# Attention and gated FFN on eight cores: first chunks' keys ahead of their values, transposes and statistics moved, and a last tile split in two

**Profile.** The page is one execution under the profiler, slowest core; times in us unless marked ns, Lnnn a source line. Parts: engine busy times, 40 slices in busy tenths (PEclk is TensorE's granted clock), DMA queues, the critical chain, the costliest instruction groups (busy, mean ns, idle before and its releaser), DMA issues.

```text
span 1311.4 us, 14730 instructions; the slowest of 8 cores (1304.0 to 1311.4 us)
## 1 busy us (share of the span) xinstructions
PE 1262.5 (96%) x5980; PEld 581.7 (44%) x6100; DVE 336.3 (26%) x535; ACT 167.3 (13%) x247; POOL 74.2 (6%) x142
## 2 busy tenths in 40 slices
PE   5799999989999999999999999999999999999997
PEld 2344444454444444444444444444444444444443
DVE  0024343666776011101110111011100031040435
ACT  0110002214556110111011101110110000000000
POOL 3100000000000000001000000000000000000000
PEclk9999999999999999999999999999999999999999
DMA  9899989642964444354983443433403446464544
GB/s 142 129 228 230 231 249 202 222 179 104 217 209 147 86 87 86 64 96 74 164 147 65 76 85 65 86 75 66 94 2 106 73 78 145 73 145 79 99 135 192
DMA packets 34321, 165.01 MB, mean 126 GB/s; under 512 B 4048, under 2 KB 4176, under 8 KB 20944
## 3 DMA queue, kind: packets, MB, share of 16 engines
q0 software_dynamic: 19872, 94.38, 42.1%
q1 hardware_dynamic: 14384, 69.69, 14.8%
HBM read 241.65 MB, written 16.78 MB: 197 GB/s over the span
## 4 chain that ended last, share of the span: by engine, by line
PE 91%; DMA 4%; DVE 2%; issue 2%; POOL 1%; ACT 0%; DVEq 0%; ACTq 0%; POOLq 0%
PE pb L695 46%; PE pb L870 23%; PE pb L307 7%; PE pb L302 5%; DMA wk<-wkd 3%; PE pb L578 2%; PE pb L511 2%; PE pb L620 1%; PE pb L353 1%; PE pb L371 1%; DMA xch<-xT 1%; PE pb L517 1%; PE pb L461 1%; PE pb L557 0%; DVE y L624 0%
## 5 line engine op out<-in xcount | busy, mean ns | idle before, releaser
L695 PE MATMUL pb<-x1T,gu 128*128 128x512 bf16 x2758 | 605.7, 379 | 3.2
L695 PEld LDWEIGHTS pb<-x1T,gu 128*128 128x128 bf16 x2816 | 275.3, 98 | 331.4 <-issue 0.3
L870 PE MATMUL pb<-dT,hT 128*128 128x512 bf16 x1380 | 302.7, 379 | 1.9 <-DVE hT L713 0.4
L870 PEld LDWEIGHTS pb<-dT,hT 128*128 128x128 bf16 x1408 | 137.7, 98 | 166.8 <-issue 0.9
L713 DVE SCALAR_TENSOR_TENSOR hT<-pb,usc,sil 128x512 bf16<-128x512 f32 x88 | 66.0, 750 | 515.7 <-PE pb L695 515.7
L707 ACT ACTIVATE sil<-pb,gsc 128x512 f32<-128x512 f32 x88 | 60.5, 687 | 513.0 <-PE pb L695 512.9
L307 PE MATMUL pb<-wv,xch 128*128 128x512 bf16 x501 | 114.7, 383 | 0.6
L302 PE MATMUL pb<-xch,wk 128*128 128x512 bf16 x377 | 88.4, 391 | 22.1 <-DMA xch<-xT 21.6
L891 DVE SCALAR_TENSOR_TENSOR y<-pb,dsb 128x512 f32<-128x512 f32 x32 | 22.1, 691 | 217.1 <-PE pb L870 216.9
L307 PEld LDWEIGHTS pb<-wv,xch 128*128 128x128 bf16 x512 | 50.3, 99 | 61.2 <-issue 3.3
L302 PEld LDWEIGHTS pb<-xch,wk 128*128 128x128 bf16 x384 | 37.9, 100 | 70.4 <-issue 28.9
(11 more groups left out here) (89 smaller groups left out, 434.0 us busy)
## 6 DMA issues: line engine op xcount, KB each, us to landing
gu<-gud POOLq DMA_DIRECT2D x46, 1024.0 KB, 8.4
dT<-dnd POOLq DMA_DIRECT2D x44, 512.0 KB, 5.0
stg<-wqd SPq DMA_DIRECT2D x16, 1024.0 KB, 15.3
stg<-prd SPq DMA_DIRECT2D x16, 1024.0 KB, 6.1
xch<-xT POOLq DMA_DIRECT2D x30, 512.0 KB, 16.8
y<-xq SPq DMA_DIRECT2D x8, 1024.0 KB, 7.1
x1fd<-y SPq DMA_DIRECT2D x8, 1024.0 KB, 6.5
x1r<-x1fd SPq DMA_DIRECT2D x4, 2048.0 KB, 14.9
```

Of the source, the lines that this page charges most:

```text
L695: tm = P.pe(lambda e, ct=ct: e.matmul(bank[bk][:], gu[s][:, w, ct, :], x1T[tch][:, ct, :], start=(ct == 0), stop=(ct == CT - 1)), [tg, bf[ ...
L870: return P.pe(lambda e: e.matmul(bank[tt][:], hT[tt // 4][:, it, (tt % 4) * 128:(tt % 4 + 1) * 128], dT[s % 8][:, it % 4, :], start=(it == ...
```

**Starting point.**

| what | value |
|---|---|
| median of 3 runs | 1315.15 us |
| profiled execution: time, span | 1313.23 us, 1311.4 us |
| PE busy | 1262.5 us (96%) |
| idle of PE before L302 (keys), of it ended by xch transfers | 22.1 us, 21.6 us |
| PE busy in 0 to 20, 20 to 40, 40 to 60, 60 to 80 us | 8.87, 14.39, 14.90, 19.89 us |
| PE busy in 220 to 260, 260 to 300, 300 to 340 us | 38.02, 36.09, 37.13 us |
| casting queue (q0): moved, share of 16 engines' span | 94.38 MB, 42.1% |
| hardware queue (q1): moved, share | 69.69 MB, 14.8% |
| query bias broadcast (1024 KB) issued at | 66.03 us |
| mean weight load in L870 | 98 ns |

**Task.**

```
Q = x @ WQ.T + bQ                      # x (2, 4096, 2048), 16 heads of 128
K = x @ WK.T + bK ; V = x @ WV.T + bV  # 4 groups of 128, tiled 4 times over the heads
scores = Q @ K.T over all 2048 columns, causal       # one score matrix, not one per head
attn = softmax(scores) / sqrt(128)
x = layernorm(x + (attn @ V) @ proj)
h = silu((x @ gate_w.T) * gate_s) * ((x @ up_w.T) * up_s)   # 5632 wide
x = layernorm(x + (h @ down_w.T) * down_s)
```

**Patch.** At the start the order of transfers becomes weights of K with chunk 0, chunk 1, weights of V, chunk 2, and the products K0, K1, V0, V1; x has a third buffer, which lies where the folded `proj` comes later. The first one to three transposes of tiles 3 to 0 (`turn_ahead`) are issued ahead of a value group; the first fold of `proj` is issued ahead of the first of these groups; the two halves of the key bias are made before the attention part; scores of tiles 6 and 7 take chunks below 6 first. `bn_stats` leaves `project` and is issued later (`stats`). In the last pass the last tile runs its matmuls from 16 to 43 for 384 columns, then for the other 128 into bank 0, which are scaled and added apart; its norm is cut in two pieces of 640 columns on VectorE and two of 384 on ScalarE, each engine's stores on its own queue.

```diff
+    xch = [sb("xch%d" % i, [CT, 512], BF16, kb) for i, kb in enumerate((32, 48, 128))]
+    XB = [0, 1, 2, 1, 0, 1, 0, 1]
...
     for p, (lo, hi) in enumerate(zip(cuts0, cuts0[1:])):
         load_piece(wk, wkd, lo, hi, "wk%d" % p, t_wk)
         load_piece(xch[0], xT[0], lo, hi, "xa%d" % p, t_x[0])
-        load_piece(wv, wvd, lo, hi, "wv%d" % p, t_wv)
-    load_x(1, [t_wk[14]])
+    load_x(1, [t_wk[8]])
+    for p in range(4):
+        load_piece(wv, wvd, 4 * p, 4 * p + 4, "wv%d" % p, t_wv, [t_x[0][15]])
+    load_x(2, [t_wv[7]])
...
-    kv_first()
-    stage_wq(1, t_x[1][15])
+    k_outer(0, cuts0, 0)
+    k_outer(1, [0, 4, 8, 12, 16], 4)
+    v_outer(0, 0)
+    stage_wq(1, t_wv[15])
...
-        if j < 5:
-            load_x(j + 1, [t_kv[j - 1], t_own[j - 1]])
+        if 1 < j < 5:
+            u = (None, None, 1, 0, 3)[j]
+            load_x(j + 1, [t_kv[u], t_own[u]])
...
+    t1 = P.ve(lambda e: e.tensor_copy(bkh[:, :, 0], bkc[:]), [t_c["bkc"]])
+    t_bkh = P.ve(lambda e: e.tensor_sub(bkh[:, :, 1], bkc[:], bkh[:, :, 0]), [t1])
     def query_keys():
-        t1 = P.ve(lambda e: e.tensor_copy(bkh[:, :, 0], bkc[:]), [t_c["bkc"]])
-        t_bkh = P.ve(lambda e: e.tensor_sub(bkh[:, :, 1], bkc[:], bkh[:, :, 0]), [t1])
...
-        for c in range(i, -1, -1):
+        for c in [c for c in range(i, -1, -1) if c < HI] + [c for c in range(i, -1, -1) if c >= HI]:
...
+    def turn_ahead(i):
+        turned[i] = [turn_p(i, c) for c in range(i, max(i - 3, -1), -1)]
...
+    folds_pj(1)
     v_group(6, 0, 0)
     q_turn(5, 5)
-    folds_pj(1)
...
     folds_pj(1)
+    turn_ahead(3)
     v_group(6, 1, 0)
...
         project(lo, 2, 0)
-        values(i, {1: part(lo, 3, 1), i - 1: lambda lo=lo: norm_a(lo),
+        stats(lo, (0, 1, 2))
+        values(i, {1: lambda lo=lo: (project(lo, 3, 1), stats(lo, (3,))), i - 1: lambda lo=lo: norm_a(lo),
...
+            narrow = ch == 3 and tt == NT - 1
+            for lo, hi, bk in [(0, 384, tt), (384, 512, 0)] if narrow else [(0, 512, tt)]:
...
+                    pieces = [(1280, 1664, "scalar"), (0, 640, "vector"), (1664, D, "scalar"),
+                              (640, 1280, "vector")]
```

More of the change, by code:

```diff
@@ L134, in build_program @@
     xown4 = [sb("xown4", [CT, 128], BF16, 192), sb("xown5", [CT, 128], BF16, 196)]
-    xch = [sb("xch0", [CT, 512], BF16, 32), sb("xch1", [CT, 512], BF16, 48)]
+    xch = [sb("xch%d" % i, [CT, 512], BF16, kb) for i, kb in enumerate((32, 48, 128))]
+    XB = [0, 1, 2, 1, 0, 1, 0, 1]
     stg = [sb("stg%d" % i, [4, 512], F32, 168 + 8 * i) for i in range(3)]
@@ L159, in build_program @@
     x1r = sb("x1r", [NT, 512], F32, 184)
+    x1n = sb("x1n", [128], F32, 205.5)
     dsb = [sb("dsb0", [512], F32, 200), sb("dsb1", [512], F32, 202)]
@@ L189, in build_program @@
     rstd = small("rstd", [2])
-    st2 = sb("st2", [NT, 4, 6], F32, 204)
+    st2 = sb("st2", [NT, 5, 6], F32, 204)
     mv2 = sb("mv2", [NT, 2], F32, 205)
@@ L212, in load_x @@
         for p in range(4):
-            load_piece(xch[j % 2], xT[j], 4 * p, 4 * p + 4, "x%d_%d" % (j % 2, p), t_x[j],
+            load_piece(xch[XB[j]], xT[j], 4 * p, 4 * p + 4, "x%d_%d" % (XB[j], p), t_x[j],
                        waits if p == 0 else ())
@@ L302, in mm_k @@
         return P.pe(lambda e: e.matmul(
-            bank[bk][:], wk[:, ct, dq * 128:(dq + 1) * 128], xch[j % 2][:, ct, :],
+            bank[bk][:], wk[:, ct, dq * 128:(dq + 1) * 128], xch[XB[j]][:, ct, :],
             start=(ct == 0), stop=(ct == CT - 1)), waits, inc)
@@ L307, in mm_v @@
         return P.pe(lambda e: e.matmul(
-            bank[bk][:], xch[j % 2][:, ct, sv * 128:(sv + 1) * 128], wv[:, ct, :],
+            bank[bk][:], xch[XB[j]][:, ct, sv * 128:(sv + 1) * 128], wv[:, ct, :],
             start=(ct == 0), stop=(ct == CT - 1)), waits, inc)
@@ L320, in v_group, with k_outer, v_outer @@
         t_kv[j] = tm
[L322 to L328, removed]
     def own_copy(j):
         dst = xown[:, :, j * 128:(j + 1) * 128] if j < 4 else xown4[j - 4][:]
-        t_own[j] = P.ve(lambda e: e.tensor_copy(dst, xch[j % 2][:, :, 0:128]),
+        t_own[j] = P.ve(lambda e: e.tensor_copy(dst, xch[XB[j]][:, :, 0:128]),
                         [t_x[j][ct] for ct in range(CT)])
-    def kv_first():
-        for lo, hi in zip(cuts0, cuts0[1:]):
+    def k_outer(j, cuts, b0):
+        for lo, hi in zip(cuts, cuts[1:]):
             for dq in range(4):
                 for ct in range(lo, hi):
-                    tm = mm_k(0, dq, ct, dq, [t_wk[ct], t_x[0][ct]], ct == CT - 1)
+                    tm = mm_k(j, dq, ct, b0 + dq, [t_wk[ct], t_x[j][ct]], ct == CT - 1)
                 if hi == CT:
-                    evac_k(0, dq, dq, tm)
+                    evac_k(j, dq, b0 + dq, tm)
+    def v_outer(j, b0):
+        for lo in range(0, CT, 4):
             for sv in range(4):
[L343 to L348, removed]
+                for ct in range(lo, lo + 4):
+                    tm = mm_v(j, sv, ct, b0 + sv, [t_wv[ct], bf[b0 + sv] if ct == 0 else None],
+                              ct == CT - 1)
+                if lo + 4 == CT:
+                    evac_v(j, sv, b0 + sv, tm)
+        t_kv[j] = tm
+        own_copy(j)
     def q_batch():
@@ L368, in q_tile @@
     def q_tile(i, bk):
-        src = xown4[i - 4][:] if i < 6 else xch[i % 2][:, :, 0:128]
+        src = xown4[i - 4][:] if i < 6 else xch[XB[i]][:, :, 0:128]
         for ct in range(CT):
@@ L395, in build_program @@
     for j in range(1, HI):
-        if j < 5:
-            load_x(j + 1, [t_kv[j - 1], t_own[j - 1]])
-        if j == 1:
-            k_outer(j)
-        else:
+        if 1 < j < 5:
+            u = (None, None, 1, 0, 3)[j]
+            load_x(j + 1, [t_kv[u], t_own[u]])
+        if j > 1:
             for dq in range(4):
@@ L403, in build_program @@
         tk = t_kT[j][3]
-        for sv in range(4):
-            v_group(j, sv, 4 + sv)
-        own_copy(j)
+        if j == 1:
+            v_outer(1, 4)
+        else:
+            for sv in range(4):
+                v_group(j, sv, 4 + sv)
+            own_copy(j)
         if j == 1:
@@ L483, in build_program @@
     t_stat = [None] * NT
+    t_y = [[None] * 4 for _ in range(NT)]
     t_rec = [None] * NT
@@ L517, in scores @@
                     tm = P.pe(lambda e, c=c, ct=ct, bk=bk: e.matmul(
-                        bank[bk][:], qw[:, ct, (i - HI) * 128:(i - HI + 1) * 128], xch[c % 2][:, ct, :],
+                        bank[bk][:], qw[:, ct, (i - HI) * 128:(i - HI + 1) * 128], xch[XB[c]][:, ct, :],
                         start=(ct == 0), stop=(ct == CT - 1 and c < i)),
@@ L564, in turn_p @@
         return r, tv
+    turned = {}
+    def turn_ahead(i):
+        turned[i] = [turn_p(i, c) for c in range(i, max(i - 3, -1), -1)]
     def values(i, hooks=None):
@@ L568, in values @@
         cs = list(range(i, -1, -1))
-        ready = {}
+        ready = dict(enumerate(turned.get(i, [])))
         for m in range(len(cs) + 2):
-            if m < len(cs):
+            if m < len(cs) and m not in ready:
                 ready[m] = turn_p(i, cs[m])
@@ L627, in project, with stats @@
             [tm, t_rec[i], t_xq[i]])
-        ts = P.ve(lambda e: e.bn_stats(out=st[:, h, c, :], in_=y1[b][:, c * 512:(c + 1) * 512]),
-                  [ty])
         t_zT[i % 4] = tm
-        if c == 3:
+        t_y[i][c] = ty
+    def stats(i, cols):
+        b, h = buf1[place[i]], place[i] % 2
+        for c in cols:
+            ts = P.ve(lambda e, c=c: e.bn_stats(out=st[:, h, c, :], in_=y1[b][:, c * 512:(c + 1) * 512]),
+                      [t_y[i][c]])
+        if cols[-1] == 3:
             t1 = P.ve(lambda e: e.bn_aggr(out=mv[:, h, :], in_=st[:, h].rearrange("p a s -> p (a s)")),
@@ L735, in build_program @@
     turn_z(3)
+    turn_ahead(2)
     v_group(6, 3, 0)
@@ L744, in build_program @@
     turn_z(2)
+    turn_ahead(1)
     v_group(7, 0, 0)
@@ L757, in build_program @@
     q_turn(7, 5)
+    turn_ahead(0)
     v_group(7, 2, 1)
@@ L799, in build_program @@
     project(7, 3, 6)
+    stats(7, (0, 1, 2, 3))
     turn_z(4)
@@ L803, in build_program @@
     load_gu(4)
[L804 to L816, removed]
+    for n, i in ((1, 6), (2, 5), (3, 4)):
+        project(i, 0, 7)
+        project(i, 1, 6)
+        unit(n, 0, 0, 1, u_more, [lambda: stats(i, (0, 1)), part(i, 2, 7), part(i, 3, 6),
+                                  lambda: stats(i, (2, 3)), lambda: turn_x1(i + 1),
+                                  lambda: norm_a(i)])
+        norm_b(i)
+        if n == 1:
+            load_gu(5)
     unit(4, 0, 0, 1, u_more)
@@ L866, in down, with mm @@
             [t_st1[i] for i in range(NT)] + (gate_end if ch == 0 else [t_add[NT - 1]]))
-        def mm(tt, it, waits, inc):
+        def mm(tt, it, waits, inc, lo=0, hi=512, bk=None):
             s = ch * 11 + it // 4
             return P.pe(lambda e: e.matmul(
-                bank[tt][:], hT[tt // 4][:, it, (tt % 4) * 128:(tt % 4 + 1) * 128], dT[s % 8][:, it % 4, :],
```

(53 more changed lines are left out.)

**Forecast.** The prediction took the matrix engine, busy for 96% of the span, to set the time. Gains of 3.5 us at the start, 4 in attention and 1 at the end sum to 8.5 us, giving 1306.7 us, range 1301.5 to 1312.

**After the run.** About level: a run takes 0.43% more time than it did.

The changed kernel takes 1321.13 us against 1315.09 us (medians of six executions each): 1.0043 times the kernel before, 95% interval [1.0029, 1.0056]. It is slower, where 1306.7 us was forecast. Ratios and averages over executions leave out the slow ones, in which the cores of one half of the chip ran at a lower clock (here one of six, 1372.44 us), while the medians keep them, so a ratio differs a little from the quotient of two medians. The profiled execution took 1319.42 us, with a span of 1317.9 us on its slowest core (before 1313.23 and 1311.4 us).

What follows compares the result with a forecast made beforehand.

Steps and rivals of the forecast that it cites:

- the new order of the scores of tiles 7 and 6: Attention stretch: reordered scores were to remove nearly all of a 1.2 us wait.
- The transposes moved ahead of the value groups: Attention stretch: transposes issued ahead were to remove about 1.5 of 2.5 us of waits.
- Early bias halves and an earlier first fold: Attention stretch: bias halves made early were to remove nearly all of a 1.3 us wait.
- Statistics apart: Attention stretch: statistics issued apart were to remove about 1 of 2.7 us, since they only move on the vector engine.
- The start: First keys and values, waiting for transfers: 3.5 us gained, values 1 beginning near 66 us instead of 69.65.
- a dip of the transfers that closes: Start: requests queued earlier should close the dip of the DMA share, estimated at 5 us.
- the broadcast of the query bias: Start: now beside the value weights, its 1 MB costs about 3 us, not all of it hidden.
- The end: Last vector steps and norm: net gain of 1 us after the cost of the split matmuls.
- three shorter vector steps: End: three vector steps of 0.69 us shrink to 128 columns, gaining about 1.5 us.
- the shared norm: End: the norm's 1.92 us is shared by two engines, gaining about 0.7 us.
- 28 more short products: End: the split adds 28 short matmuls whose 98 ns weight loads no longer hide, costing about 1.2 us.
- the danger that the prediction named: Start: bias broadcast and query weights' staging delay value weights and chunk 2; keys 2 wait some 7 us, ending near 1316 us.

**Why the prediction was wrong.**

**The main cause is the new order of the scores of tiles 7 and 6.** The prediction counted it as a gain of 1.2 us, the wait for the reworked queries. Put into the kernel before by itself it makes that kernel 0.31% slower (1320.75 against 1317.24 us, interval of the ratio 1.0019 to 1.0042), against 0.43% for the whole change, which was measured on another chip. On the average core that is 4.1 us, where the whole change lost 4.5 of its 6.9 us in this place. The step that failed is the reading of a wait as a price without asking what runs beside it: just there VectorE does the last two folds (it adds up the copies of `proj`), 3.9 us. Before, TensorE covered them with two groups of 16 products, 6.9 us for two evacuations. The new order puts groups of four first, 0.86 us each with two banks, and TensorE waits 3.7 us for the first evacuation, in place of 0.9 to 1.2 us. With the first addition of these two folds left out, 2.5 us less of VectorE, the wait was 1.0 us. With the old order back in the changed kernel, the first score of tile 7 to the first projection took 13.0 to 13.2 us on all cores, behind a wait of 0.9 to 1.2 us, against 17.8 to 18.2; that kernel still took 1.0025 times the kernel before. The Trainium skill, "PSUM — Partial Sum Buffer", section "Engine vs sequencer instructions", says that VectorE's queue is strictly first in, first out; the trace agrees: the evacuation starts at 292.86 us, right behind the last fold, though its bank was full some 3.6 us earlier.

**The clock was left out.** On the slowest core 16 products behind the 3.69 us wait took 5.38 us instead of 3.62, and behind a 2.29 us wait 5.30 us, with the granted clock at 0.82 to 0.86 around them and 1.00 before the change. So these two waits cost about 1.7 us more there than they last. Behind the first wait it was so on all eight cores (5.3 to 5.5 us), behind the second on four. Together with a fall at 274 to 283 us on four cores the half level took an estimated 3.6 us of the average core, against 0.2 us before: about half of the 6.9 us lost. The prediction took waits at their length. The Trainium skill, "TensorE: Matmul & The Clock Gate", Part 1, says that the array runs at 1.2 GHz when idle and is released by activity; the trace agrees in kind: the half level stands behind waits, though not behind each of the 2.3 us ones.

**The transposes moved ahead of the value groups** were counted as 1.5 us of gain. They did take the waits for their copies from 2.5 to 1.3 us, but the third group of tile 2 then waited 2.3 to 2.5 us on every core for a bank that VectorE empties behind a fold. With the old order of scores the kernel took 1.0025 times the kernel before with three groups, 0.9990 with two and 0.9990 with none. So the first two groups gain nothing. That the third group is a second cause of the loss is likely and not shown: the run with three groups was on another chip, and its part from the query batch to the query-key products took 88.8 us, where the whole change, with the same instructions and the same wait there, took 84.7, against 84.6 before the change. What was left of the change without the new order and the third group gained 0.1% (1314.39 against 1315.40 us).

**Early bias halves and an earlier first fold** were counted as nearly all of a 1.3 us wait. They removed it, but the copy that tile 0's last transposes need (`lzn`), the same VectorE queue one step earlier, now holds TensorE for 1.5 us on the slowest core and 1.4 to 3.3 us over all eight (before for over 1 us on three cores). In this part VectorE waits for the folds' weights (7.3 us in four waits in the changed kernel, 5.9 before), and TensorE can't run ahead of it: 84.6 us before, 84.7 after. The gain was turned into new waits.

**Statistics apart**, issued later than the projections, were counted as 1 us. The projections' wait went from 2.7 to 2.9 us; from the first projection to the first gate product the time fell by 0.4 us.

**The start** was counted as 3.5 us: 5 us for a dip of the transfers that closes, less half of about 3 us for the broadcast of the query bias. Between the slowest cores of the two kernels the keys of chunk 2, and with them the values of chunk 1 ahead of them, come 1.1 us earlier, and alone the new start gave a ratio of 1.0009. Timeline of the changed kernel:

```profile
49.06 0.33 SPq L231 DMA_DIRECT2D stg<-bqr  x1
...
57.88 24.59 PE L311 MATMUL pb<-wv,xch 128*128 128x512 bf16 x109 [1.13 <-DMA wv<-wvd]
...
64.62 63.85 SPq L247 DMA_DIRECT2D stg<-wqd  x10
...
82.31 13.98 PE L306 MATMUL pb<-xch,wk 128*128 128x512 bf16 x63
```

Chunk 1 lands at 49.06 us (the bias broadcast waits for it) instead of 66.03, and the dip did close: 193 GB/s from 40 to 60 us instead of 111. But the fourth tensor, now the value weights, lands at 64.62 us (the staging waits for it), 1.4 us before chunk 1 did. The term was mis-sized: about 3 us of bias broadcast stand in the middle, and the prediction let half of that be hidden. On the average core the start even lost 1.7 us; put alone into the kernel before it cost 1.8 us over all executions. Before, each pair of neighbouring cores had one that began the keys of chunk 2 early, at 75.4 to 78.9 us, and one late, at 81.5 to 83.5 us; after, all lie between 79.2 and 82.7 us, though on another chip the new start alone spread from 79.3 to 87.3 us. That two cores share a memory would explain it, which is not shown. The Trainium skill, "Perfetto Trace Analysis", section "Roofline", gives 358 GB/s as a core's share when both cores of a pair read. The page of the kernel before has 241.65 MB read, which is two bytes for each byte of the casting queue (94.38 MB) and one for the 69.69 MB of the other queue less 16.78 MB written. Of the 3.35 MB moved from 20 to 40 us 3.08 MB were casting, so the trace comes to an estimated 321 GB/s, a tenth below that share. No run here loaded one core of a pair alone.

**The end** was counted as 1 us (1.5 us for three shorter vector steps and 0.7 for the shared norm, less 1.2 for 28 more short products) and lost 0.3 to 0.5. The 28 short products cost 0.1 us, not 1.2. The gain didn't come either:

```profile
1306.34 1.35 DVE L949 TENSOR_SCALAR y<-y,mv,lv 128x2048 f32<-128x2048 f32 x1 [0.70 <-ACT lv L937]
1307.60 0.68 DVE L917 SCALAR_TENSOR_TENSOR y<-pb,dsb 128x512 f32<-128x512 f32 x1
...
1309.66 0.27 DVE L917 SCALAR_TENSOR_TENSOR x1n<-pb,dsb 128x128 f32<-128x128 f32 x1
...
1312.08 0.21 DVE L944 TENSOR_SCALAR lv<-mv,lv 128x1 f32<-128x1 f32 x1 [0.70 <-ACT lv L937]
...
1312.39 0.71 ACT L954 ACTIVATE y<-y,lv 128x384 f32<-128x384 f32 x1 [0.41 <-DVE lv L944]
...
1313.60 0.71 ACT L954 ACTIVATE y<-y,lv 128x384 f32<-128x384 f32 x1 [0.51 <-ACT y L954]
```

The wide part's three steps start behind the norm of the tile before, so the narrow part starts at 1309.66 us, 0.9 us after the last product (1308.74). And ScalarE, with 0.71 us for each 384 columns, an extra step for its bias and its store issued between, ends at 1314.31 us, 2.23 us after the norm began; the four pieces on VectorE took 1.92 us.

What was right: the wait for the bias halves and for the queries did vanish, and the danger that the prediction named, the broadcast in front of the value weights, took most of the start's gain. It is not the main reason why the kernel became slower; the start's 1.7 us on the average core are the second largest part of the 6.9.

**What to carry to other kernels.**

Before a wait is taken out by reordering, look at what the other engine does in that moment: long groups of products beside a busy evacuating engine are cover, and short ones need two free banks that it must empty. Work moved ahead must not need a buffer that is freed by something queued behind other work; here two groups fitted three banks and three didn't. Where an in-order engine is held by transfers, the engine that was moved up waited for it at the next place; to take out the waits for the transfers first is the natural next step, which no run here tried.

**What was not expected of the hardware.**

The clock fell behind the 3.7 us wait on all eight cores, behind the 2.3 us wait, which all eight have, on four, and on four behind a wait of 1.5 to 3.3 us with small products after it; all stood between long busy stretches. 16 products of 512 columns then took up to 5.5 us instead of 3.62. Short products were cheap: 28 of 128 columns and 28 of 384 took only 0.1 us longer than 28 of 512. The same instructions between the same marks took 84.7 us on one chip and 88.8 and 86.2 us in two kernels on another, on the average of eight cores, so parts of two kernels are best compared on one chip and over more than one execution.
